# A fused token, state-space and expert kernel: other orders of its jobs on five engines

## The edit

Six lists are replaced: the orders of TensorE, VectorE, ScalarE, GpSimd and of the DMA queue, and the list that places the splitting of the weights in the first turns. No job is added, removed or altered. The turn begins at another job, so many offsets change by one without a change of order. Of the lists of TensorE and GpSimd all is shown, of the others the lines around the state chain.

```diff
 PE_ORDER = (
-    "down:5@-1 mixC:0@1 gate:6@-1 tab@-1 bup:1@-4 bdown:0@-4 up:6@-1 gate:7@-1 in:0:0@1 "
-    "up:7@-1 in:0:1@1 gate:8@-1 down:6@-1 in:0:2@1 up:8@-1 us:0:0@0 gate:9@-1 us:0:1@0 "
-    "up:9@-1 down:7@-1 bTC:2@-4 btail:1@-4 us:1:0@0 gate:10@-1 down:8@-1 up:10@-1 us:1:1@0 "
-    "down:9@-1 mixA:1@1 gate:11@-1 down:10@-1 mixC:1@1 bgate:2@-4 mlpA:0@0 up:11@-1 mlpC:0@0 "
-    "bup:2@-4 down:11@-1 in:1:0@1 btail:2@-4 in:1:1@1 route:0@0 gate:0@0 in:1:2@1 bdown:1@-4 "
-    "up:0@0 bTA:0@-3 gate:1@0 mlpA:1@0 up:1@0 bTC:0@-3 gate:2@0 mlpC:1@0 up:2@0 "
-    "bdown:2@-4 act:0:0@1 bgate:0@-3 act:0:1@1 rank:0@0 bup:0@-3 poolp:0@2 down:0@0 bTA:1@-3 "
-    "route:1@0 btail:0@-3 down:1@0 gate:3@0 act:1:0@1 up:3@0 act:1:1@1 rank:1@0 gate:4@0 "
-    "dtds@1 down:2@0 gate:5@0 bTC:1@-3 bTA:2@-3 up:4@0 down:3@0 up:5@0 down:4@0 "
-    "poolp:1@2 bgate:1@-3 mixA:0@2 "
+    "up:6@-1 in:0:2@1 up:7@-1 bdown:0@-4 gate:8@-1 bTC:2@-4 gate:9@-1 up:8@-1 down:6@-1 "
+    "up:9@-1 us:0:0@0 down:7@-1 btail:1@-4 us:0:1@0 gate:10@-1 us:1:0@0 up:10@-1 mixA:1@1 "
+    "down:8@-1 bgate:2@-4 us:1:1@0 mixC:1@1 down:9@-1 bup:2@-4 gate:11@-1 mlpA:0@0 up:11@-1 "
+    "poolp:0@2 btail:2@-4 mlpC:0@0 down:10@-1 down:11@-1 in:1:0@1 gate:0@0 in:1:1@1 in:1:2@1 "
+    "up:0@0 gate:1@0 bTA:0@-3 route:0@0 up:1@0 bdown:1@-4 act:0:0@1 gate:2@0 bTC:0@-3 "
+    "up:2@0 act:0:1@1 bgate:0@-3 mlpA:1@0 rank:0@0 bup:0@-3 mlpC:1@0 bdown:2@-4 bTA:1@-3 "
+    "btail:0@-3 bTA:2@-3 gate:3@0 down:0@0 bTC:1@-3 route:1@0 down:1@0 gate:4@0 up:3@0 "
+    "act:1:0@1 down:2@0 rank:1@0 up:4@0 act:1:1@1 poolp:1@2 mixA:0@2 gate:5@0 mixC:0@2 "
+    "up:5@0 bgate:1@-3 down:3@0 dtds@1 bup:1@-3 tab@0 down:4@0 in:0:0@2 gate:6@0 "
+    "down:5@0 in:0:1@2 gate:7@0 "
 )
 DVE_ORDER = (
...
-    "pool:1@3 hid:4@0 pool:2@3 pool:3@3 sp0@1 dAlo:0@-3 bAlo:2@-3 hid:5@0 pool:4@3 "
...
-    "scan0@1 hid:6@0 pool:5@3 scan1@1 scan2@1 scan3@1 hid:7@0 conv:0:0@2 hid:8@0 "
-    "hfev:0:0@1 hfev:0:1@1 "
+    "result:0@-1 conv:0:0@1 hid:6@-1 scan0@0 hid:7@-1 scan1@0 scan2@0 scan3@0 dAlo:1@-4 "
+    "hid:8@-1 conv:0:1@1 bClo:2@-4 hid:9@-1 hfev:0:0@0 pool:11@2 hfev:0:1@0 bht:1@-4 statsf:0@0 "
...
+    "mixAlo:0@2 pool:8@3 mixClo:0@2 hid:5@0 pool:9@3 stats:1@2 tabd1@0 sp0@1 bhm:1@-3 "
...
 )
 ACT_ORDER = (
...
-    "csilu:1:0@0 gtanh:0@-1 ysc:2@-5 yzev:0:0@0 bsm:0@-4 csilu:1:1@0 yzev:0:1@0 csilu:1:2@0 poolev:0@1 "
-    "bAhi:1@-4 bst:0@-4 silu:3@-1 yzev:1:0@0 gtanh:1@-1 yzev:1:1@0 dAhi:0@-4 dsev@0 silu:4@-1 "
-    "bChi:1@-4 silu:5@-1 exp1@0 norm:0@1 bAhi:2@-4 ln@0 poolev:1@1 dChi:0@-4 mixAhi:0@1 "
-    "bsm:1@-4 mixChi:0@1 exp2@0 tanh@0 silu:6@-1 ysc:0@-4 silu:7@-1 dAhi:1@-4 inev:0:0@1 "
...
+    "gtanh:0@-1 yzev:0:1@0 mlpAhi:1@-1 bsm:0@-4 mlpChi:1@-1 bAhi:1@-4 ysc:2@-5 bAhi:2@-4 bst:0@-4 "
+    "bChi:1@-4 silu:3@-1 csilu:1:0@0 dAhi:0@-4 csilu:1:1@0 csilu:1:2@0 norm:0@1 silu:4@-1 gtanh:1@-1 "
+    "yzev:1:0@0 yzev:1:1@0 poolev:1@1 dChi:0@-4 mixAhi:0@1 mixChi:0@1 silu:5@-1 bsm:1@-4 dsev@0 "
+    "exp1@0 ln@0 inev:0:0@1 exp2@0 silu:6@-1 tanh@0 dAhi:1@-4 silu:7@-1 inev:0:1@1 "
...
 )
 POOL_ORDER = (
-    "badd:1@-5 addy:0:0@0 addy:0:1@0 badd:2@-5 addy:1:0@0 addy:1:1@0 rstd:0@1 scat:0@-1 scanin@0 "
-    "rstd:1@1 scat:1@-1 tscat@-1 rstdf:0@0 badd:0@-4 rstdf:1@0 "
+    "addy:1:0@-1 addy:1:1@-1 badd:2@-6 rstd:1@0 scanin@-1 tscat@-2 scat:1@-2 rstdf:0@-1 rstdf:1@-1 "
+    "badd:0@-5 addy:0:0@0 badd:1@-5 addy:0:1@0 rstd:0@1 scat:0@-1 "
 )
...
```

More of the change, by code:

```diff
@@ L21 @@
 PE_ORDER = (
[10 rows of a table removed]
[10 rows of a table added]
 )
 DVE_ORDER = (
[11 rows of a table removed]
[11 rows of a table added]
 )
 ACT_ORDER = (
[8 rows of a table removed]
[8 rows of a table added]
 )
 POOL_ORDER = (
-    "badd:1@-5 addy:0:0@0 addy:0:1@0 badd:2@-5 addy:1:0@0 addy:1:1@0 rstd:0@1 scat:0@-1 scanin@0 "
-    "rstd:1@1 scat:1@-1 tscat@-1 rstdf:0@0 badd:0@-4 rstdf:1@0 "
+    "addy:1:0@-1 addy:1:1@-1 badd:2@-6 rstd:1@0 scanin@-1 tscat@-2 scat:1@-2 rstdf:0@-1 rstdf:1@-1 "
+    "badd:0@-5 addy:0:0@0 badd:1@-5 addy:0:1@0 rstd:0@1 scat:0@-1 "
 )
 SP_ORDER = (
[4 rows of a table removed]
[4 rows of a table added]
 )
 HI_ORDER = (
-    "norm:0@0 norm:0@0 csilu:0:0@0 inev:1:0@0 yzev:1:1@0 exp1@0 mlpChi:0@0 inev:1:0@1 yzev:0:1@1 "
-    "silu:3@0 dsev@1 exp1@1 mlpChi:0@1 inev:1:0@2 yzev:0:1@2 silu:3@1 "
+    "norm:0@0 poolev:1@0 mixAhi:0@0 inev:0:0@0 yzev:0:1@0 csilu:1:2@0 yzev:1:1@0 mixAhi:1@1 mlpAhi:0@0 "
+    "inev:1:1@1 silu:3@0 gtanh:1@0 yzev:1:1@1 silu:10@0 mlpAhi:0@1 inev:1:1@2 "
 )
```

## What the kernel has to compute

```python
h = concat([einsum('bcij,ce->bije', pool16x16(x), channel_weights).reshape(B, 196, 192), txt], axis=1)
xn = layernorm(layernorm(h))                       # with ln_g, ln_b
x_act = silu(causal_conv4(xn @ W_in + b_in))       # 384 channels
xs, ds = split(x_act @ W_xp + b_xp, [192])
dt = softplus(x_act @ W_dt + b_dt)                 # 16 states
bterm = ds * exp(-dt / 2)
v = scan(v * exp(-dt) + bterm)                     # along the tokens
us = exp(-k * dt) * v + bterm * expm1(-k * dt) / expm1(-dt)
h = h + concat([xs + us @ W_us + b_us, x_act[..., 192:]]) @ W_out + b_out
z = layernorm(h)
gates, idx = top_k(softmax(z @ router_w), 2)       # renormalised
routed = sum(gates * expert_mlp[idx](z))
shared = silu(z @ ws_gate) * (z @ ws_up) @ ws_down
alpha = sigmoid(z @ sg_w + sg_b)
out = h + alpha * shared + (1 - alpha) * routed
```

## The kernel as it stood

| what | value |
|---|---|
| time before, median of three runs | 2623.6 us (2612.56 to 2624.7) |
| the profiled execution's own time / its span | 2611.35 us / 2609.6 us |
| TensorE matmul busy | 2357.5 us, 90% of the span |
| VectorE busy | 2193.5 us, 84% |
| ScalarE busy | 1478.3 us, 57% |
| GpSimd busy | 1436.0 us, 55% |
| stretch 400 to 2200 us: TensorE busy, granted clock | 1760.10 us of 1800, 0.99 |
| the same stretch: VectorE, ScalarE, GpSimd busy | 1687.83, 1129.00, 1079.88 us |
| stretch 2300 to 2610 us: TensorE busy | 207.22 us of 310 (81.98 + 73.48 + 51.76) |
| GpSimd, one indirect DMA that adds to the output / that scatters rows | 1652 ns / 1018 ns |

### Profiler output for the unedited kernel

One profiled execution on the slowest core, in us unless ns is written; L12 is line 12 of the kernel. 1 busy time (PEld: TensorE's weight loads), 2 busy tenths in 40 slices (PEclk: granted clock), 3 DMA queues, 4 the chain that ended last, 5 costly groups with the idle time before them and its releaser, 6 DMA issues. The chain is left out here.

```text
span 2609.6 us, 51862 instructions
## 1 busy us (share of the span) xinstructions
PE 2357.5 (90%) x15899; PEld 2233.4 (86%) x15899; DVE 2193.5 (84%) x7359; ACT 1478.3 (57%) x3446; POOL 1436.0 (55%) x1471
## 2 busy tenths in 40 slices
PE   3478999999999999999999999999999999996773
PEld 2368899999999999999999999999999999996662
DVE  3689999999998999999999999899999999863431
ACT  0445566666666665566566666666666656653441
POOL 1123436666655656555655666565565666655465
PEclk9879999999999999999999999999999999998886
DMA  4456456666665656566666565565666665445761
GB/s 127 144 176 207 125 174 182 180 178 172 174 175 160 171 156 168 155 182 178 173 174 174 173 177 158 150 174 160 180 183 178 186 170 151 109 113 155 204 173 35
DMA packets 349673, 426.36 MB, mean 163 GB/s; under 512 B 58977, under 2 KB 313522, under 8 KB 335830
## 3 DMA queue, kind: packets, MB, share of 16 engines
q1 hardware_dynamic: 256604, 355.15, 42.3%
q0 software_dynamic: 86688, 65.95, 15.1%
q10 hardware_dynamic: 6106, 1.96, 0.4%
HBM read 330.99 MB, written 96.11 MB: 164 GB/s over the span
## 5 line engine op out<-in xcount | busy, mean ns | idle before, releaser
L760 POOL DMA_INDIRECT out_dram<-y,idx x360 | 594.9, 1652 | 473.5 <-ACT y L980 256.7
L745 POOL DMA_INDIRECT expert_rows<-xnf,pos x384 | 390.9, 1018 | 135.8 <-issue 132.6
L1492 PE MATMUL acc<-dnw,hid 128*108 128x192 f32 x2304 | 450.2, 332 | 13.3 <-DVE hid L1290 13.1
L1098 DVE TENSOR_REDUCE pooled<-ring 128x28 f32<-128x448 f32 x672 | 398.0, 612 | 70.3 <-DMA ring<-in_x_dram 66.4
L1492 PEld LDWEIGHTS acc<-dnw,hid 128*108 128x108 f32 x2304 | 374.1, 175 | 28.4 <-DVE hid L1290 24.9
L1127 DVE SCALAR_TENSOR_TENSOR conv<-xin,taps,conv 128x324 f32<-128x324 f32 x576 | 338.5, 588 | 16.5 <-ACT conv L901 1.1
L1492 PE MATMUL gu<-mlpA_hi,upA_hi 128*128 128x324 f32 x768 | 305.4, 398 | 0.0
L980 ACT ACTIVATE y<-acc,gk 108x192 f32<-108x192 f32 x420 | 142.0, 423 | 205.6 <-issue 96.4
L1492 PE MATMUL misc<-actw,conv 128*108 128x224 f32 x1152 | 239.7, 354 | 0.7 <-ACT conv L906 0.7
L1492 PE MATMUL gu<-mlpA_hi,upA_lo 128*128 128x324 f32 x768 | 240.3, 313 | 0.0
L1492 PE MATMUL gu<-mlpC,upC_lo 128*128 128x324 f32 x768 | 239.8, 312 | 0.0
(11 more groups left out here) (290 smaller groups left out, 6386.0 us busy)
## 6 DMA issues: line engine op xcount, KB each, us to landing
ring<-in_x_dram SPq DMA_DIRECT2D x1344, 112.0 KB
wb<-expert_weights SPq DMA_DIRECT2D x105, 1152.0 KB, 7.1
rows<-expert_rows SPq DMA_DIRECT2D x93, 330.8 KB
out_dram<-res SPq DMA_DIRECT2D x64, 243.0 KB
out_dram<-y,idx POOLq DMA_INDIRECT x420
expert_weights<-wb SPq DMA_DIRECT2D x8, 768.0 KB, 8.3
expert_rows<-xnf,pos POOLq DMA_INDIRECT x384, 2.7
h<-in_txt_dram SPq DMA_DIRECT2D x64, 81.0 KB
```

The source lines that it names most:

```text
L745: pool.indirect_dma_start(xs[:, :], bass.IndirectOffsetOnAxis(ap=pos[0:TM, q.z, b, 3 * r + m:3 * r + m + 1], axis=0), xnf[0:TM, q.z, b, m, ...
L760: pool.indirect_dma_start(out_rows, bass.IndirectOffsetOnAxis(ap=idx[0:TM, j.z, n, t:t + 1], axis=0), y[0:TM, p, t, :], None, compute_op=A ...
L1098: dve.tensor_reduce(pooled[:, tile, 2 * G * j:2 * G * (j + 1)], ring[:, c % RING, :].rearrange("p (t k) -> p t k", k=PATCH), AX_X, ALU.add ...
L1492: return nc.tensor.matmul(dst, w, m, start=start, stop=stop)
```

## A guess before measuring

TensorE was taken to bound the even turns, busy 1760.10 of 1800 us. From 2623.6 us, at most 72 us were removed and 32 us added: 2584, stated as 2588 us, range 2545 to 2640.

## On the chip

Change in run time: -0.68%.

| what | before | after |
|---|---|---|
| time, median of eight runs each | 2614.92 us (2607.76 to 2624.7) | 2596.51 us (2595.7 to 2600.6) |
| the profiled execution / its span | 2611.35 / 2609.6 us | 2596.68 / 2595.0 us |
| TensorE, VectorE, ScalarE, GpSimd busy | 2357.5, 2193.5, 1478.3, 1436.0 us | 2354.1, 2180.3, 1396.1, 1415.3 us |
| first and last `us` product start at | 136.8, 2309.6 us | 150.6, 2294.6 us |
| first and last shared down product | 166.8, 2367.0 us | 185.8, 2353.1 us |

The ratio is 0.9932 with a 95% interval of 0.9905 to 0.9959: faster by 0.7%, 18 us of the medians and 14.6 us of the two spans. Beside the later runs the kernel before was timed again in four comparisons, with medians of 2612.78 to 2619.89 us. One of those runs (2640.43 us) was in the chip's slower state, and no reading here rests on it.

What follows compares the result with a forecast made beforehand.

Steps and rivals of the forecast that it cites:

- The wait for GpSimd would go: At the transposes `dtds`: TensorE's wait for GpSimd's copy into zs goes, 1.5 us a turn, 49 us in 32 turns.
- The clock would give up to 23 us more: On TensorE right behind that wait: the clock no longer falls to its half, worth up to 23 us in 32 turns.
- A new wait of 32 us at `us`: In the chain's second half, between `dtds` and `us:0:0`: a wait of about 1 us a turn comes back, 32 us.
- The start would cost nothing: In the first turns, before the even ones: no change of time, taken as nothing because the work is unchanged.
- The strongest way to the other side: From `dtds` to `us` 20 us needed: TensorE waits 3 us a turn, about 2670 us; slower by over 0.5%: 0.20.

## Review

### Why the prediction was right in its direction and too large in its size

It said 2588 us, 36 us under the median it started from (2623.6, of three runs). Measured are 2596.51 us and a change of 18 us, half of that. The main cause of the gain is that TensorE no longer waits for GpSimd at the transposes `dtds`; what fell short is the clock, and what was left out is the start.

- *The wait for GpSimd would go, since seven jobs cover it in place of two, worth 49 us.* Right, and the main cause of the gain. It was 42.3 us in all, since 7 of the 32 turns had none, four of them among the first five; none is left. The prediction gave TensorE's seven jobs as the reason, at 7 us; they took 5.5 us in the traced turn (1086.55 to 1092.06), and they are one of two halves. The other is that GpSimd no longer has four output adds between the additions of the two images. With these adds put back in the new kernel TensorE waited 5 us in each turn and the kernel took 2741.65 us. With the transposes moved right behind the last `act` product it waited 2.4 us in each turn and took 2660.02 us. And with the adds moved alone, in the kernel before, the wait went but another of 66.2 us came, by the lists because GpSimd's `rstd` fell behind; that kernel took 2664.73 us.
- *The clock would give up to 23 us more.* Too large; the prediction called it an upper bound and took it whole into its sum. The granted clock between 400 and 2200 us rose from 0.99 to 1.00, and TensorE's time for a product fell from 143.9 to 142.9 ns, 12 us over this stretch. At the start the clock is worse than before (0.95 and not 1.00 between 200 and 300 us), so that over the way from the first to the last `us` product TensorE's busy time falls by 5.5 us only (2102.51 to 2097.00). The Trainium skill ("TensorE: Matmul & The Clock Gate", the part on the HAM clock gate) says that the default state is throttled and activity releases it. The trace agrees as far as one wait can show it: right behind the wait of 3.3 us the products of 324 columns started 0.27 us apart, and later, with TensorE at work again, 0.14 to 0.15.
- *A new wait of 32 us at `us`.* The place was right, the size too large: 19.5 us in all, 13.6 of them after the first down product. The scan's inputs came 6.2 us behind the transposes instead of 14.8. That they would come earlier was forecast, "but barely"; it was 8.6 us, and two table loads of 1.28 us that no longer stand in ScalarE's part of the chain were not in the account. A wait of 7.3 us for the split of a block and one of 3.3 us for the results came as well, which the prediction had not listed. With them the new waits in the turns come to 24 us, where 32 were taken for `us` alone.
- *The start would cost nothing, since its work is unchanged.* This is the step that failed. The start lost 13.8 us by the first `us` product and 19.0 us by the first down product. The work is the same, but the lists are in order, and the new ones pool further ahead: all 21 chunks of turn 2 stand ahead of the first hidden tile of turn 0, where 12 did. In the even turns no wait of TensorE comes from it; at the start VectorE stands for chunks and text that sit in one DMA queue with the pieces of weights (5.1 us for a chunk at 139.6 us, 5.2 us for the text at 172.1 us).
- *Why that loss could not be had back is only known in part.* Four kernels took away one gate after another (image loads of turns 1 and 2 cut to 16 of 224 columns, the first three turns in the old manner, the text early, the last chunks behind the hidden tile). Each moved what it aimed at, by up to 12 us, and with whole loads the first down product of turn 1 came at 254.9 us (first three turns in the old manner), 255.2 us (the text early as well) and 253.9 us (last chunks behind the hidden tile as well), against 254.3 us in the kernel after. The whole times, 2596.36, 2596.71 and 2598.17 us, stayed where the kernel after has its own. With the short loads in both kernels, that product came 18.6 us later with the new lists than with the old. What sets this point stays open.
- *The strongest way to the other side*, 20 us from the transposes to `us`, did not come: it took 15.4 us.

In sum, by the `us` products: +13.8 at the start, -28.8 in the turns, +0.4 at the end, 14.6 us less in the span. Forecast were 0, -40 and 0, rounded to a gain of 36. In the turns TensorE's idle time fell by 23.3 us where 17 were forecast (49 less 32), and its busy time by 5.5 where 23 were: two errors of opposite sign, so a part of the agreement is luck. The main cause of the outcome is the wait for GpSimd's copy, 38.5 us of 1800 in the even turns, that is gone.

### What to carry to other kernels

When engines run through fixed lists, a wait that ends last has two ends, the producer's list and the consumer's. Try a change of either alone on paper, for it can be worse than nothing: here the producer's alone cost 50 us over the kernel before, and the new kernel with one of the two undone cost 64 and 145 us over the whole change. Look behind the job that is moved as well: what it now stands ahead of waits for it. And a schedule for even turns has a price before the turns are even: how far ahead a stage runs decides what the first turns must wait for, and this is not seen in any stretch of the even part.

### What the runs showed that was not expected

- The kernel before scatters more than the one after: 2596.94 to 2623.68 us in 12 runs on one chip against 2595.7 to 2600.6 us in eight. From `dtds` to `dtds` the turns from the fifth on took 69.7 to 70.1 us in the kernel after, but for the last (65.0), and 68.9 to 73.7 before, where the wait at `dtds` came to anything from nothing to 3.3 us. A wait alone does not make the scatter: with 2.4 us of it in every turn (the transposes moved forward) four runs lay within 3.4 us. What makes it is not shown.
- ScalarE's order of jobs, with no job changed, took its table loads from four in a turn to two, 59 loads or 75.7 us of its busy time in all. What it is worth in time was not measured.
- At the start a chunk of which 16 of 224 columns are loaded landed only 2.5 us earlier than a whole one (86.3 and 88.8 us), with the DMA queue's rows of 0.3 to 3.4 us each one behind the other.
- Moving only the text loads forward in the DMA queue's list made the first down product 5.7 us later (191.5 us): the queue then stood 10.2 us waiting for the buffer of that text, and the chunks behind it came late.
